# Order of PSUM fills in a transposed selective scan, and where y of paired directions is summed

**Profile.** One profiled execution on the slowest core, in us unless ns is written; L12 is line 12 of the kernel. 1 busy time (PEld: TensorE's weight loads), 2 busy tenths in 40 slices (PEclk: granted clock), 3 DMA queues, 4 the chain that ended last, 5 costly groups with the idle time before them and its releaser, 6 DMA issues. The chain is left out here.

```text
span 2829.5 us, 29669 instructions
## 1 busy us (share of the span) xinstructions
PE 2447.8 (87%) x8914; PEld 1280.0 (45%) x8914; DVE 2217.8 (78%) x5825; ACT 1787.3 (63%) x1674; POOL 1513.1 (53%) x955
## 2 busy tenths in 40 slices
PE   6699989899999999999999898999986886579996
PEld 4244444444444444444444444444443443269982
DVE  7388898888888888889888888889898479463336
ACT  2567677777777767777767777777764463513336
POOL 0257777667666666666666666776665266100001
PEclk9589999999999989999999999999998898779996
DMA  1000000000000000000000000000000110101110
GB/s 50 3 0 9 14 12 17 1 26 9 1 1 1 1 1 1 0 9 9 6 16 1 12 9 9 9 9 9 1 1 1 52 25 0 33 1 35 35 40 29
DMA packets 14469, 35.19 MB, mean 12 GB/s; under 512 B 3222, under 2 KB 9934, under 8 KB 13643
## 3 DMA queue, kind: packets, MB, share of 16 engines
q1 hardware_dynamic: 13682, 31.76, 4.0%
q0 software_dynamic: 464, 1.48, 0.2%
q10 hardware_dynamic: 168, 0.06, 0.0%
HBM read 27.82 MB, written 5.48 MB: 12 GB/s over the span
## 5 line engine op out<-in xcount | busy, mean ns | idle before, releaser
L455 PE MATMUL n_ps_sum<-n_hr,s_tri 128*128 128x384 f32 (+1 forms) x2432 | 1094.2, 548 | 140.8 <-DVE n_hr L711 140.8
L711 DVE SCALAR_TENSOR_TENSOR n_hr<-n_ps_sum,n_bcs,n_phi 128x192 f32<-128x192 f32 x2432 | 890.1, 405 | 260.1 <-PE n_ps_sum L455 254.5
L700 DVE SCALAR_TENSOR_TENSOR n_hr<-n_wgt,n_bcs,n_ps_m 127x192 f32<-127x192 f32 x2432 | 881.2, 401 | 0.1
L455 PEld LDWEIGHTS n_ps_sum<-n_hr,s_tri 128*128 128x128 f32 (+1 forms) x2432 | 393.3, 195 | 637.7 <-issue 428.0
L521 ACT ACTIVATE n_wgt<-n_ps_s,s_eps 127x1024 f32<-127x1024 f32 x456 | 491.6, 1112 | 191.6 <-PE n_ps_s L395 189.8
L595 POOL TENSOR_TENSOR n_quarter<-n_quarter,n_hr 127x768 f32<-127x768 f32 x152 | 275.5, 1812 | 589.5 <-DVE n_hr L711 586.9
L395 PE MATMUL n_ps_s<-s_adiag,n_cum 32*127 32x512 f32 x1824 | 492.3, 692 | 46.5 <-ACT n_phi L512 21.2
L505 ACT ACTIVATE n_phi<-n_ps_s 127x2048 f32<-127x2048 f32 x152 | 285.4, 1877 | 203.7 <-PE n_ps_s L395 202.4
L596 POOL TENSOR_TENSOR n_quarter<-n_quarter,n_hr 127x768 f32<-127x768 f32 x152 | 318.9, 2098 | 11.9
L592 POOL TENSOR_TENSOR n_quarter<-n_hr 127x768 f32<-127x768 f32 x152 | 275.9, 1815 | 64.9 <-DVE n_hr L711 56.3
L395 PEld LDWEIGHTS n_ps_s<-s_adiag,n_cum 32*127 32x127 f32 x1824 | 134.7, 195 | 310.3 <-issue 129.5
(11 more groups left out here) (220 smaller groups left out, 3097.9 us busy)
## 6 DMA issues: line engine op xcount, KB each, us to landing
s_tw<-in_tw SPq DMA_DIRECT2D x8, 648.0 KB, 4.9
n_xs<-n_xb SPq DMA_DIRECT2D x6, 576.0 KB, 2.8
p_ti<-in_ti SPq DMA_DIRECT2D x8, 432.0 KB, 4.0
n_xb<-n_xs SPq DMA_DIRECT2D x6, 571.5 KB, 4.1
s_low<-n_xs SPq DMA_DIRECT2D x4, 571.5 KB, 4.1
f_x<-in_x SPq DMA_DIRECT2D x2, 864.0 KB, 8.6
g_x<-in_x SPq DMA_DIRECT2D x2, 864.0 KB, 7.9
c_x<-in_x SPq DMA_DIRECT2D x2, 864.0 KB, 7.4
```

Source lines behind the costliest of these rows:

```text
L455: nc.tensor.matmul(ps_sum[:, g % 2, 0:2 * E], s.tri[0:rows, k % 2, :], hr[0:rows, b, n0:n0 + 2, :].rearrange("p n e -> p (n e)"), start=Tr ...
L700: ins = v_.scalar_tensor_tensor(hr[0:CH, b, n, :], wgt[0:CH, q % 2, n, :], bcs[0:CH, q % 3, n:n + 1], ps_m[0:CH, q % 2, 0:E], ALU.mult, AL ...
L711: ins = v_.scalar_tensor_tensor(hr[:, b, n, :], ps_sum[:, g % 2, i * E:(i + 1) * E], bcs[:, q % 3, N + n:N + n + 1], phi[:, q % 3, n, :], ...
```

**Old kernel.**

| what | value |
|---|---|
| median of 3 runs | 2860.8 us (2840.33 to 2863.49) |
| profiled execution, its own time | 2831.31 us |
| span of the profile | 2829.5 us |
| TensorE matmuls busy | 2447.8 us, 87% |
| VectorE busy | 2217.8 us, 78% |
| ScalarE busy | 1787.3 us, 63% |
| GpSimd busy | 1513.1 us, 53% |
| granted TensorE clock, 600 to 1000 us | 0.96 |
| VectorE busy in the same 400 us | 348.86 us |
| TensorE busy in the same 400 us | 365.28 us |

**Computes.**

```python
# B=2 images, E=192 channels, N=16 states, L=2304 positions, 4 directions
xs = jnp.stack([xf, xf[..., ::-1], xt, xt[..., ::-1]], axis=1)
dbc = jnp.einsum('bkcl,krc->bkrl', xs, x_proj_w)
dlt, b, c = (dbc[:, :, :R], dbc[:, :, R:R + N], dbc[:, :, R + N:])
dlt = jnp.einsum('bkrl,kdr->bkdl', dlt, dt_proj_w) + dt_proj_b[None, :, :, None]
dlt = jax.nn.softplus(dlt)
dA = dlt[..., None] * A_log[None, :, :, None, :]
phi = jnp.exp(-jnp.cumsum(dA, axis=3))
dbx = dlt[..., None] * jnp.swapaxes(b, 2, 3)[:, :, None] * xs[..., None]
h = phi * jnp.cumsum(dbx / (phi + 1e-12), axis=3)
y = jnp.einsum('bkdln,bknl->bkdl', h, c) + Ds[None, :, :, None]
y1 = y[:, 0]
y2 = y[:, 1, :, ::-1]
y3 = jnp.swapaxes(y[:, 2].reshape(Bs, E, Ws, Hs), 2, 3).reshape(Bs, E, L)
y4 = jnp.swapaxes(y[:, 3, :, ::-1].reshape(Bs, E, Ws, Hs), 2, 3).reshape(Bs, E, L)
ys = (y1 + y2 + y3 + y4).reshape(Bs, E, Hs, Ws)
```

**Modification.**

- The third fill of step T+1 goes from place 3 or 4 to place 1, ahead of the preparation in the order of banks.
- At place 6 TensorE waits once until all earlier fills have been read, and then makes both fills of step T+2.
- A preparation's products stand one each at places 2, 3 and 4 instead of all at place 3, one slot later than before; ScalarE reads the preparation at the end of its slot, behind the exponential of the third fill. The preparations of a block never share a slot.
- y of directions 0 and 2 is not turned back. It is stored from `ysl` to DRAM (127 x 192, one DMA a step), loaded again in directions 1 and 3, and added on GpSimd, so TensorE turns back and VectorE adds y for half of the steps. In the loops that build the schedule, `joins(q)` is true for directions 1 and 3.
- The permutation copies and their DMAs are issued inside the slots, in order with the new DMAs.

```diff
-    slots = range(-10, Q + 2)
+    slots = range(-9, Q + 2)
...
+    joined = lambda q: sum(st[0] % 2 for st in steps[:q + 1])
+    like = lambda q: sum(st[0] % 2 == steps[q][0] % 2 for st in steps[q % 2:q + 1:2])
+    joins = lambda q: steps[q][0] % 2 == 1
+    kept_at = {(st[0], st[1], st[2]): q for q, st in enumerate(steps)}
+    partner = lambda q: kept_at[steps[q][0] - 1, steps[q][1], steps[q][2]]
...
     prep_in = {}
     for n, (_, _, _, f) in enumerate(blocks):
-        late = n > 0 and blocks[n - 1][2] == 2
-        for T, piece in ((f - 10 + late, ("rows", n)), (f - 9 + late, ("dt", n, 0)), (f - 8, ("dt", n, 1))):
-            prep_in.setdefault(T, []).append(piece)
+        prep_in[f - 9], prep_in[f - 8], prep_in[f - 7] = ("rows", n), ("dt", n, 0), ("dt", n, 1)
     DT_TILES = (slice(0, 2), slice(2, 3))
...
-        order = prep_in.get(T, []) + [(T + 1, 2)] * valid(T + 1)
+        order = [(T + 1, 2)] * valid(T + 1) + [prep_in[U] for U in (T,) if U in prep_in]
         first_two[T + 2] = (0, 1) if (n + len(order)) % 2 == 0 else (1, 0)
         for piece in order + [(T + 2, j) for j in first_two[T + 2] if valid(T + 2)]:
             fill_of[piece] = n
             n += 1
     last_fill = lambda q: fill_of[q, 2] + 1
+
+    PERMUTE = list(range(9, 25, 3))
...
+        yin = sb("n_yin", [128, 2, E])
+        ys = nc.dram_tensor("n_ys", (K // 2, NCH, B, CH, E), F32).ap()
         xs = nc.dram_tensor("n_xs", (EM, TILES, LP), F32).ap()
         psum = lambda name, n: ctx.enter_context(nc.psum_tensor(name, [128, n, BANK], F32))
...
+                if valid(T - 1) and not joins(T - 1):
+                    k, c, b, _ = steps[T - 1]
+                    sp.wait_ge(y_row, T)
+                    sp.dma_start(ys[k // 2, c, b], ysl[0:CH, (T - 1) % 2, :]).then_inc(y_saved[(T - 1) % 2], 16)
+                if valid(T + 1) and joins(T + 1):
+                    k, c, b, _ = steps[T + 1]
+                    before = partner(T + 1)
+                    sp.wait_ge(y_saved[before % 2], 16 * like(before))
+                    sp.wait_ge(y_row, T)
+                    sp.dma_start(yin[0:CH, (T + 1) % 2, :], ys[k // 2, c, b]).then_inc(y_loaded[(T + 1) % 2], 16)
...
                     pe.wait_ge(taken, fills - 1)
                 fills += 1
                 return 2 * ((fills - 1) % 2)
+
+            def wait_both():
+
+                if fills >= 1:
+                    pe.wait_ge(taken, fills)
             def decay_sums(q, j):
...
-            def step_rows(n):
-
+            def step_rows(n, a):
+
+                nonlocal prep_bank
                 k, _, size, _ = blocks[n]
-                if k >= 2:
-                    pe.wait_ge(weights_in[k % 2], 64)
-                    pe.wait_ge(x_in[n % 3], 16 * len([v for v in range(NB // 2, n + 1) if v % 3 == n % 3]))
-                at, x = free_banks(), positions(n)
-                for a in range(TILES):
-                    mm = nc.tensor.matmul(ps_s[0:B * R, at, 0:CH * size], s.x_dt[:, k % 2, a, :], x[:, a, :],
-                                          start=(a == 0), stop=(a == TILES - 1))
-                mm.then_inc(filled, 1)
-
-            def steps_of(n, g):
-
+                if a == 0:
+                    if k >= 2:
+                        pe.wait_ge(weights_in[k % 2], 64)
+                        pe.wait_ge(x_in[n % 3], 16 * len([v for v in range(NB // 2, n + 1) if v % 3 == n % 3]))
+                    prep_bank = free_banks()
+                mm = nc.tensor.matmul(ps_s[0:B * R, prep_bank, 0:CH * size], s.x_dt[:, k % 2, a, :],
+                                      positions(n)[:, a, :], start=(a == 0), stop=(a == TILES - 1))
+                if a == TILES - 1:
+                    mm.then_inc(filled, 1)
+
+            def steps_of(n, g, i):
+
+                nonlocal prep_bank
                 k, _, size, _ = blocks[n]
-                if g == 0:
-                    pe.wait_ge(dlt_ready, n + 1)
-                at = free_banks()
-                for i, t in enumerate(range(TILES)[DT_TILES[g]]):
-                    mm = nc.tensor.matmul(ps_s[:, at + i, 0:CH * size], s.wdt[:, k % 2, t, :], dlt[:, 0:CH * size],
-                                          start=True, stop=True)
-                mm.then_inc(filled, 1)
+                t = 2 * g + i
+                if g == 0 and i == 0:
+                    pe.wait_ge(taken, fill_of["rows", n] + 1)
+                if i == 0:
+                    prep_bank = free_banks()
+                mm = nc.tensor.matmul(ps_s[:, prep_bank + i, 0:CH * size], s.wdt[:, k % 2, t, :], dlt[:, 0:CH * size],
+                                      start=True, stop=True)
+                if t:
+                    mm.then_inc(filled, 1)
+
+            def prepare(T, i):
+
+                kind, n = prep_in[T][:2]
+                if kind == "rows":
+                    step_rows(n, i)
+                elif 2 * prep_in[T][2] + i < TILES and i < 2:
+                    steps_of(n, prep_in[T][2], i)
             def turn_dtx(q):
...
-                if q >= 3:
-                    pe.wait_ge(y_added, q - 2)
+                if q >= 3 and joins(q - 3):
+                    pe.wait_ge(y_added, joined(q - 3))
...
                     q, p = (T, i - 2) if i >= 2 else (T - 1, NP - 2 + i)
                     if valid(q):
                         running_sum(q, p)
-                    if i == 0 and valid(T - 2):
+                    if i == 0 and valid(T - 2) and joins(T - 2):
                         turn_back(T - 2)
-                    if i == 2 and valid(T + 1):
+                    if i == 1 and valid(T + 1):
+                        decay_sums(T + 1, 2)
+                    if i in (2, 3, 4) and T in prep_in:
+                        prepare(T, i - 2)
+                    if i == 3 and valid(T + 1):
                         turn_dtx(T + 1)
-                    if i == 3:
-                        for piece in prep_in.get(T, []):
-                            if piece[0] == "rows":
-                                step_rows(piece[1])
-                            else:
-                                steps_of(*piece[1:])
-                    if i == 3 + (T in prep_in) and valid(T + 1):
-                        decay_sums(T + 1, 2)
                     if i == 5 and valid(T + 1):
                         turn_bc(T + 1)
                     if i == 6 and valid(T + 2):
+
+                        wait_both()
                         for j in first_two[T + 2]:
                             decay_sums(T + 2, j)
...
                 if valid(q):
                     for j in first_two[q]:
                         gate_of(q, j).then_inc(taken, 1)
-                for piece in prep_in.get(T, []):
-                    if piece[0] == "rows":
-                        copy_rows(piece[1])
-                    else:
-                        steps_of(*piece[1:])
                 if valid(q):
                     gate_of(q, 2).then_inc(gated, 1)
                     decay_of_last(q).then_inc(taken, 1)
-                if T + 8 in first_of:
-                    exp_of(first_of[T + 8])
+                if T in prep_in:
+                    if prep_in[T][0] == "rows":
+                        copy_rows(prep_in[T][1])
+                    else:
+                        steps_of(*prep_in[T][1:])
+                if T + 7 in first_of:
+                    exp_of(first_of[T + 7])
...
                 link(pool, pool_step, p_.tensor_tensor(x[:, 0:2], x[:, 0:2], x[:, 2:4], ALU.add))
-                if q >= 2:
-                    pool.wait_ge(y_back, q - 1)
+                if joins(q):
+                    pool.wait_ge(y_loaded[q % 2], 16 * like(q))
+                    link(pool, pool_step, p_.tensor_tensor(x[:, 1], x[:, 1], yin[0:CH, q % 2, :], ALU.add))
+                if q >= 2 and joins(q - 2):
+                    pool.wait_ge(y_back, joined(q - 2))
+                elif q >= 2:
+                    pool.wait_ge(y_saved[q % 2], 16 * like(q - 2))
                 p_.tensor_tensor(ysl[0:CH, q % 2, :], x[:, 0], x[:, 1], ALU.add).then_inc(y_row, 1)
...
-                dve.wait_ge(y_back, q + 1)
+                dve.wait_ge(y_back, joined(q))
                 for out, row, dsum in ((y[:, b, cols], ps_m[:, at, 256:256 + m], s.dsum[:, 0:1]),
                                        (y[half, 2, cols], ps_m[half, at, 384:384 + m], s.dsum[half, 1:2])):
-                    if k == 0:
+                    if k == 1:
                         ins = v_.tensor_scalar(out, row, dsum, None, ALU.add)
-                    elif k == 2:
+                    else:
                         ins = v_.tensor_copy(out, row)
-                    else:
-                        ins = v_.tensor_tensor(out, out, row, ALU.add)
...
-                    if i == 1 and valid(T - 2):
+                    if i == 1 and valid(T - 2) and joins(T - 2):
                         add_y(T - 2)
```

(36 more changed lines are left out.)

**Estimate beforehand.** The prediction took VectorE to set the scan's pace, losing 245.0 us waiting for running sums. From 2860.8 us it took 63 us of savings and added 113 and 10 us of waiting: about 2921 us, predicted as 2920, range 2790 to 2970 us.

**After the run.** Run time went up by 10.4%.

The changed kernel takes 3150.87 us (median of 4 runs, 3120.67 to 3163.11) against 2850.57 us for the kernel before (4 runs with those of the comparison): a ratio of 1.104, 95% interval 1.093 to 1.115. The profiled execution took 3140.19 us, its span is 3138.4 us. Nearly the whole loss lies in the scan, whose last step begins at 2458 us instead of 2152 us.

The account below looks back on a forecast made before the run.

Parts of the forecast that it names:

- the blocking itself: At place 1 TensorE, done by 1251.6, blocks until the first gate ends at 1252.53; VectorE's states gain 1.25 us of waiting.
- 90 slots at 1.25 us: Slots of the scan in which the new wait at place 1 was counted as not hidden, 113 us.
- the sum at full clock: Whole forecast for the kernel: 2860.8 - 63 + 113 + 10 = about 2921 us.
- 113 and 10 us: New waiting from the fill at place 1: 113 us in about 90 slots, 10 us more for the logarithms.
- 63 us: Saving at place 6: slots after a preparation come down to the plain wait, about 60 times 1.05 us.
- The step that failed: Behind the new wait at place 1, a fill was priced at about 1.1 us and a running sum at 0.9 us.
- 38 us on paper: Two additions leaving VectorE, 19.2 us each by one of them; most of the 38 us was expected not to be seen.
- lengthens the wait: The y addition VectorE no longer does before the states only lengthens its wait, so most of the 38 us is not seen.
- The way to the other side: TensorE catches up behind place 1, absorbing the wait; 63 and 38 us come in: 2760 us; faster by over 1%: 0.28.

**Why the prediction was wrong.**

The prediction was 2920 us with a range of 2790 to 2970 us; the kernel takes 3150.87 us, slower as forecast but by 300 us instead of 60.

**The main cause.** The cause is TensorE's clock. The third fill now stands at place 1 of the eight places of a slot, and there TensorE stands still until ScalarE's first gate (the sigmoid that reads the first pair of banks) has freed a bank: 1.58 us in a plain slot, 4.05 us in one in which ScalarE also computes the logarithm, and 296.7 us in front of all such fills instead of 46.5. After many of these pauses the granted clock falls from 2.4 to 1.2 GHz: its mean between 400 and 1800 us goes from 0.95 to 0.81. At half clock TensorE is slower than VectorE needs (1.65 us for a running sum, where VectorE in a stretch without waits comes to the next one every 1.3 us), and VectorE's wait for sums grows from 254.5 to 570.0 us. With useless products put into the pause, and nothing else changed but the waits that these products need, the clock there is 0.99 and the kernel takes 2893.35 us: 258 of the 300 us come back though TensorE does more. The kernel before with this one fill moved and nothing else takes 3031.38 us, 180 of the 300. The Trainium skill, "TensorE: Matmul & The Clock Gate", section "HAM oscillation — how this bites in real kernels", describes a matmul kernel whose waits throttle the engine again and again, so that each tile starts cold; the trace here shows the same pattern, the waits being for a PSUM bank instead of a DMA, and shows it after a pause of only 1.58 us (at 1059.27 us).

**What was right: the blocking itself.** The prediction read from three rows that TensorE would be done with place 1 about a microsecond before the gate ends, and that VectorE's states behind it would gain 1.25 us of waiting. The trace has 1.24 us at that place, and with the clock held up by the extra products it is 1.4 us in 101 plain slots, where 90 slots at 1.25 us were counted.

**What agreed by luck: the sum at full clock.** With the extra products the kernel takes 2893 us, 42 us above the kernel before, and the prediction's added waiting less savings was 60 us. But its terms were off by a factor of two and more, and they cancel. In that trace VectorE waits 252 us longer for the sum behind place 1 (255.3 instead of 3.2 us), where 113 and 10 us were predicted: the 27 slots with the logarithm alone bring 102 us, not 10. And the waits for the sum behind the two fills of place 6 fall by 154 us (from 167.2 to 13.2 us), where 63 us were predicted; they nearly vanish after plain slots too, and not only after a preparation. Nor are the 42 us the whole price apart from the clock, for with the extra products the clock is even higher than in the kernel before (0.99 against 0.95).

**The step that failed.** The sum priced the sums and fills behind the new wait at their durations from the kernel before (0.9 and 1.1 us). They were taken at full clock, from an engine that was kept busy. At half clock, 38% of the time between 400 and 1800 us, a running sum takes 1.65 us and a fill 2.08 us. The prediction asked what a wait delays, and not what it does to the engine that waits. The trace of the kernel before shows it, in one of the few slots that took 20 us there instead of 13 (TensorE's timeline, start and duration in us, idle before):

```profile
333.64 0.91 PE L455 MATMUL n_ps_sum<-n_hr,s_tri 128*128 128x384 f32 x2
336.62 0.88 PE L455 MATMUL n_ps_sum<-n_hr,s_tri 128*128 128x384 f32 x2 [2.06 <-DVE n_hr L711]
...
338.01 1.18 PE L455 MATMUL n_ps_sum<-n_hr,s_tri 128*128 128x384 f32 x2
...
341.95 1.65 PE L455 MATMUL n_ps_sum<-n_hr,s_tri 128*128 128x384 f32 x2
...
347.95 1.65 PE L455 MATMUL n_ps_sum<-n_hr,s_tri 128*128 128x384 f32 x2
...
353.91 0.91 PE L455 MATMUL n_ps_sum<-n_hr,s_tri 128*128 128x384 f32 x2
```

TensorE waits 2.06 us for VectorE, and from about 338 us until after 350 us its sums take 1.65 us. In the changed kernel's scan of 152 steps TensorE stands still 114 times for 1.5 us or longer, in the kernel before 25 times.

**y through DRAM: right in size, wrong in sign once combined.** The additions that leave VectorE were priced at 38 us on paper and mostly unseen. With the old order of fills this part alone measures 39 us of gain (2812.68 us). With the new order it costs 75 us (3150.87 us with it, 3075.36 us with every step turned back as before), most of it in directions 0 and 2, which have no turn back any more: there TensorE has less to do ahead of place 1, and stands still before the decay fills for 155.5 us instead of 145.0. That these 10 us cost so much through the clock fits its share at 1.2 GHz in direction 0 (0.41 of the time instead of 0.29), but no run isolates it from the new DMAs and GpSimd's addition. The prediction held only that the relief "lengthens the wait", and gave the longer wait no price.

**The spread preparation and the one wait for four banks.** Added to the early fill they cost 44 us (3075.36 us against 3031.38 us with the early fill alone); how much of that is the clock again was not separated. The waits behind the fills of place 6 were already down to 27.4 us with the early fill alone, so that saving, credited to both, came with the early fill.

**The way to the other side** (TensorE catches up behind place 1, 2760 us) came about by half: it does catch up, as the vanished waits behind place 6 show, but that doesn't cover the new wait, and no run here is under 2803 us.

**What to carry to other kernels.**

A semaphore wait in the queue of TensorE has two prices: the delay of what stands behind it, and the speed of that work afterwards. Before a matmul is moved to where it must wait for another engine, look in the trace at how long the queue would be idle, and in the windows at the granted clock behind idle times of that length. Where the pause can't be avoided, products that nobody needs can be worth their while, here 258 us, though the kernel with them is still 42 us slower than the one without the pause; and taking work off an engine that then only waits longer can make the kernel slower.

**What the hardware showed that was not expected.**

- One more wait a slot on TensorE (243.5 us of idle time in all), with no work moved, made the kernel 346 us slower (3197.7 against 2851.31 us).
- The granted clock fell at about 1060.9 us after a pause of 1.58 us, though TensorE was at work for 5.12 of the 6.70 us between 1053.6 and 1060.3 us; after a pause of 1.53 us in another kernel it did not fall.
- With 2722 more matmul records TensorE's total busy time was smaller, 2569.9 instead of 2579.4 us, because the others ran faster (the running sums 1058.0 instead of 1237.7 us).
- Gains did not add: y through DRAM changed the time by -39 us in one order of fills and by +75 us in the other.
